# Routing and experts of a mixture-of-experts layer as one pipeline, with an accumulating scatter for the results

## What was changed

The two sweeps over the rows become one. Each chunk is normalised once, turned once and stored normalised in a new array `hn`; four chunks stay turned in `e_xT` and are the first four shared items, the other four shared items come last and reload their rows from `hn`. Choosing experts and computing places is done chunk by chunk with running ranks (`choose`, `ranks`, `place`), each expert having a region of its own in the token list, and the list is written chunk by chunk. The logits come out with tokens on partitions (48 matmuls of 8 columns a chunk in place of 12 of 512). Shared items 0 and 1 are computed between the chunks. A slot's rows are gathered from `hn`, already normalised, into two alternating buffers, and the turning of its four tiles is spread between the products of the item before. Results are scaled by their share and added to `h` in HBM by an indirect scatter with `compute_op=ALU.add`; `ys`, the resident `e_res` and the combine phase are gone. The layer norm runs beside the last four shared items and after them. The functions that are removed can be seen in the kernel above.

```diff
...
+CHUNKS = T // CHUNK
 SLOTS = (TOPK * T + E * (CHUNK - 1)) // CHUNK
-ITEMS = SHARED + SLOTS
-NL = SLOTS * ROWS
+FRONT = 4
+FIRST_BACK = FRONT + SLOTS
+ITEMS = FIRST_BACK + CHUNKS - FRONT
+
+PREPARED = [0, 1] + list(range(FRONT, CHUNKS)) + [2, 3]
+SPARE_BLOCKS = SLOTS - TOPK * T // CHUNK
+LIST_ROWS = E * T + SPARE_BLOCKS * CHUNK
...
+    def __init__(self, n, kind, parity):
+        self.n, self.kind, self.parity = n, kind, parity
+        self.s = n - FRONT
+        self.j = {"front": 0, "slot": n - (FRONT - 1), "back": SLOTS + 1}[kind]
+        self.wbuf = (parity + 1) % 2 if kind == "slot" else 0
+        self.x = n if kind == "front" else parity
+        self.tile0 = n * ROWS + (CHUNKS - FRONT) * ROWS
+
...
-        segment(i * 2 + 2, 0, [False] * 4)
-        segment(i * 2 + 3, 1, [False] * 4)
-    for n in range(SHARED - 2, SHARED + 2):
+        segment(item(n - 1), item(n), item(n + 1), item(n + 2))
+
+    first, pairs = FRONT + 3, (SLOTS - 5) // 2
+    for n in range(2, first):
         fixed(n)
-    pairs = (SLOTS - 4) // 2
     with eng.Fori(0, pairs) as i:
-        segment(i * 2 + (SHARED + 2), 0, [True] * 4)
-        segment(i * 2 + (SHARED + 3), 1, [True] * 4)
-    for n in range(SHARED + 2 + 2 * pairs, ITEMS):
+        for n in (first, first + 1):
+            segment(*[Item(i * 2 + (n + d), "slot", (n + d) % 2) for d in (-1, 0, 1, 2)])
+    for n in range(first + 2 * pairs, ITEMS):
...
+    FINISH_AT = {FIRST_BACK + 1 + n: [("back", FIRST_BACK + n), ("front", n)] for n in range(FRONT - 1)}
+
+    def finish_buffer(kind, n):
+        return raw[n % 2] if kind == "back" else yb[n % 2]
+
+    def finish_chunk(kind, n):
+        return n - SLOTS if kind == "back" else n
+
+    LAST = [("front", FRONT - 1), ("back", ITEMS - 1)]
+    FINISH_ORDER = [x for n in sorted(FINISH_AT) for x in FINISH_AT[n]] + LAST
...
+
+        def load_rows(dst, chunk, sem):
+            sp.dma_start(dst[:, :, :], h3_v[:, rows_of(chunk), :]).then_inc(sem, 16)
+
+        def load_weights(e, j):
+            if j is not None:
+                sp.wait_ge(w_lo, j * 3 - 1)
+            sp.dma_start(wraw[:, 0:W_GU], w_in[e][:, 0:W_GU] if isinstance(e, int) else
+                         w_in[bass.ds(e, 1)].rearrange("o p n -> (o p) n")[:, 0:W_GU]).then_inc(gu_landed, 16)
+            if j is not None:
+                sp.wait_ge(w_lo, j * 3)
+            sp.dma_start(wraw[:, W_GU:], w_in[e][:, W_GU:] if isinstance(e, int) else
+                         w_in[bass.ds(e, 1)].rearrange("o p n -> (o p) n")[:, W_GU:]).then_inc(dw_landed, 16)
+
+        def slot_weights(s, j):
+            load_weights(sp.value_load(owner[0:1, bass.ds(s, 1)], min_val=0, max_val=E - 1), j)
...
+        sp.wait_ge(blank, 1)
+        for x in (hn, h3):
+            sp.dma_start(x[T:T + CHUNK, :].rearrange("(p r) d -> p r d", r=ROWS), yb[1][:, :, :])\
+              .then_inc(blank_stored, 16)
+        load_rows(yb[0], 0, base_rows[0])
+        for k in range(CHUNKS):
+            sp.wait_ge(c_normed, k + 1)
+            sp.dma_start(hn_v[:, rows_of(PREPARED[k]), :], xn[k % 2][:, :, :]).then_inc(hn_stored[k % 2], 16)
+            if k + 2 < CHUNKS:
+                load_rows(raw[k % 2], PREPARED[k + 2], raw_rows[k % 2])
...
+        def store_shared(n):
+            sp.wait_ge(d_used, n * ROWS + ROWS)
+            sp.dma_start(h3_v[:, rows_of(n), :], yb[n % 2][:, :, :]).then_inc(shared_stored, 16)
+
+        store_shared(0)
+        sp.wait_ge(shared_stored, 16)
+        load_rows(yb[0], 2, base_rows[0])
+        sp.wait_ge(rt_done, 1)
+        slot_weights(0, 1)
+        sp.wait_ge(listed, 16 * TOPK * TT)
+        for s in range(SLOTS):
+            a = sp.value_load(base[0:1, s:s + 1], min_val=0, max_val=LIST_ROWS - CHUNK)
+            sp.dma_start(idx[:, s, :, :], token_list[bass.ds(a, CHUNK), :].rearrange("(p r) o -> p r o", r=ROWS))\
+              .then_inc(idx_landed[s > 1], 16)
+
...
+            if not isinstance(it.n, int):
                 return
-            load_w(it.j + 1, it.n + 1 - SHARED)
-
-        item_segments(sp, {"down": after_down, "weights": after_weights})
-        sp.wait_ge(y_stored, 16 * SLOTS)
+            if it.n == FIRST_BACK:
+                sp.wait_ge(added, 16 * ROWS * SLOTS)
+                load_rows(raw[FIRST_BACK % 2], FRONT, raw_rows[FIRST_BACK % 2])
+                load_rows(raw[1 - FIRST_BACK % 2], FRONT + 1, raw_rows[1 - FIRST_BACK % 2])
+                load_rows(yb[0], 0, base_rows[0])
+                load_rows(yb[1], 1, base_rows[1])
+            for kind, n in FINISH_AT.get(it.n, []):
+                finished(kind, n)
+
...
-        pe.sem_inc(c_lg, 1)
-
-        def tiles(ch):
-            pe.wait_ge(c_normed, ch.k + 1)
+
+        def turn_tile(x, tile, t):
+            after(pe, x_lo, tile - 1)
+            for c in range(CD):
+                mm = pe.transpose(tp[t % 2][:, c * P:(c + 1) * P], x[:, t, c * P:(c + 1) * P], ident[:, :])
+            mm.then_inc(t_ready, 1)
+
+        def tiles(k):
+            pe.wait_ge(c_normed, k + 1)
             for t in range(ROWS):
-                pe.wait_ge(c_lo, ch.k * ROWS + (t + 1))
+                turn_tile(xn[k % 2], k * ROWS + t, t)
+
+        def logits(k):
+            pe.wait_ge(x_lo, k * ROWS + ROWS)
+            after(pe, addr_ready, k - 1)
+            out_, x = route_cols(k, 0, ROWS * E), xT[prepared_x(k)]
+            for t in range(ROWS):
                 for c in range(CD):
-                    mm = pe.transpose(tp[t % 2][:, c * P:(c + 1) * P], xc[ch.parity][:, t, c * P:(c + 1) * P],
-                                      ident[:, :])
-                mm.then_inc(c_t, 1)
-
-        def logits(ch):
-            pe.wait_ge(c_lo, ch.k * ROWS + (ROWS + 2))
-            pe.wait_ge(lt_read, ch.k + 1)
+                    mm = mm3(pe, out_[:, t * E:(t + 1) * E], [y[:, c, t * P:(t + 1) * P] for y in x],
...
+        def ranks(k):
+
+            pe.wait_ge(mb_ready, k + 1)
+            earlier, total = route_cols(k, 128, ROWS * E), route_cols(k, 256, E)
+            for t in range(ROWS):
+                for u in range(t):
+                    pe.matmul(earlier[:, t * E:(t + 1) * E], tri[:, 1, :], mb[:, k, u, :], start=u == 0, stop=False)
+                pe.matmul(earlier[:, t * E:(t + 1) * E], tri[:, 0, :], mb[:, k, t, :], start=t == 0, stop=True)
+            for t in range(ROWS):
+                mm = pe.matmul(total, tri[:, 1, :], mb[:, k, t, :], start=t == 0, stop=t == ROWS - 1)
+            mm.then_inc(px_ready, 1)
...
+        def input_tile(it, t):
+            if it is None or it.kind == "front":
+                return
+            if t == 0:
+                if it.kind == "slot":
+                    pe.wait_ge(x_landed[it.parity], (it.n - (FRONT + it.parity)) * (8 * ROWS) + 16 * ROWS)
+                else:
+                    pe.wait_ge(back_landed[it.parity], ((it.n - FIRST_BACK) // 2 + 1) * 16)
+            turn_tile(xn[it.parity], it.tile0 + t, t)
+
+        def down(it, t):
+            if t == 0:
+                pe.wait_ge(a_lo, it.n * 2 + 2)
+                pe.wait_ge(w_lo, it.j * 3 + 3)
+            after(pe, d_used, it.n * ROWS + (t - 1))
             a, w = aT[it.parity], wb[it.wbuf]
-            for t in range(ROWS):
-                pe.wait_ge(d_used, it.n * 4 + (t + 1))
-                for f in range(CF):
-                    mm = mm3(pe, dn[t % 2][:, :], [y[:, f, t * P:(t + 1) * P] for y in a], [down_w(y, f) for y in w],
-                             f == 0, f == CF - 1)
-                mm.then_inc(d_ready, 1)
-
-        pe.wait_ge(rt_done, 1)
-        item_segments(pe, {"inputs": inputs, "gu": gate_up, "down": down})
+            for f in range(CF):
+                mm = mm3(pe, dn[t % 2][:, :], [y[:, f, t * P:(t + 1) * P] for y in a], [down_w(y, f) for y in w],
+                         f == 0, f == CF - 1)
+            mm.then_inc(d_ready, 1)
...
+        ranks(3)
+        gate_up(one, 1, 1)
+        tiles(6)
+        logits(5)
+        ranks(4)
+        for t in range(ROWS):
+            down(one, t)
+        tiles(7)
+        logits(6)
+        ranks(5)
+        gate_up(two, 0, 0)
+        gate_up(two, 0, 1)
+        logits(7)
+        ranks(6)
+        gate_up(two, 1, 0)
+        ranks(7)
+        gate_up(two, 1, 1)
+
+        def segment(before, it, nxt, next_but_one):
+            gate_up(it, 0, 0)
+            input_tile(nxt, 0)
+            gate_up(it, 0, 1)
+            input_tile(nxt, 1)
+            down(before, 0)
+            down(before, 1)
+            input_tile(nxt, 2)
+            down(before, 2)
+            input_tile(nxt, 3)
+            down(before, 3)
+            gate_up(it, 1, 0)
+            gate_up(it, 1, 1)
...
+        def squares(k):
+            act.wait_ge(raw_rows[k % 2], k // 2 * 16 + 16)
+            after(act, rs_done, k - 1)
             for t in range(ROWS):
-                ins = act.activation(aT[ch.parity][t // 2][:, t % 2, :],
```

(306 more changed lines are left out.)

720 lines of the change are left out of this document (266 added, 454 removed).

## What the kernel has to compute

```python
h = _rmsnorm(x, rms_weight)
ht = h.reshape(-1, d)
logits = ht @ router_w
probs = jax.nn.softmax(logits, axis=-1)
topv, topi = jax.lax.top_k(probs, K)                 # K = 2
topv = topv / jnp.sum(topv, axis=-1, keepdims=True)
w_dense = jnp.zeros((t, e), ht.dtype).at[jnp.arange(t)[:, None], topi].set(topv)
g = jnp.einsum('td,edf->tef', ht, w_gate)
u = jnp.einsum('td,edf->tef', ht, w_up)
eo = jnp.einsum('tef,efd->ted', jax.nn.silu(g) * u, w_down)
moe = jnp.einsum('te,ted->td', w_dense, eo)
sh = jax.nn.silu(ht @ sw_gate) * (ht @ sw_up) @ sw_down
out = _layernorm(x + (moe + sh).reshape(b, s, d))
```

## Baseline

| | us |
|---|---|
| median of 3 runs | 3901.45 |
| lowest, highest | 3878.38, 3906.21 |
| the profiled execution | 3913.2 |
| its span | 3911.0 |
| TensorE matmul busy | 3063.3 (78%) |
| VectorE busy | 2845.0 (73%) |
| ScalarE busy | 1667.1 (43%) |
| GpSimd busy | 1256.4 (32%) |

### Its profile

The page is one execution under the profiler, slowest core; times in us unless marked ns, Lnnn a source line. Parts: engine busy times, 40 slices in busy tenths (PEclk is TensorE's granted clock), DMA queues, the critical chain, the costliest instruction groups (busy, mean ns, idle before and its releaser), DMA issues. The chain is left out here.

```text
span 3911.0 us, 61492 instructions
## 1 busy us (share of the span) xinstructions
PE 3063.3 (78%) x18910; PEld 2653.1 (68%) x18926; DVE 2845.0 (73%) x6890; ACT 1667.1 (43%) x4316; POOL 1256.4 (32%) x1383
## 2 busy tenths in 40 slices
PE   0233599999999999999688988889895589898840
PEld 0233498888888888889477767777773477777730
DVE  8999688888878788888577777766764556666645
ACT  3323344344444343444256656554654324444412
POOL 5666333333333333333122222221211332222235
PEclk9999999999999999999878989876876899999975
DMA  2001200000000000010100000000003004454535
GB/s 83 34 32 38 72 18 17 17 19 17 17 17 17 17 17 17 17 26 18 47 17 12 22 22 11 22 11 22 11 11 113 17 1 127 166 185 153 173 111 190
DMA packets 121436, 190.97 MB, mean 49 GB/s; under 512 B 74865, under 2 KB 77554, under 8 KB 115090
## 3 DMA queue, kind: packets, MB, share of 16 engines
q1 hardware_dynamic: 106642, 147.96, 11.2%
q0 software_dynamic: 14592, 41.04, 3.8%
HBM read 131.22 MB, written 57.75 MB: 48 GB/s over the span
## 5 line engine op out<-in xcount | busy, mean ns | idle before, releaser
L818 ACT ACTIVATE prob<-prob,mx 128x128 f32<-128x128 f32 (+1 forms) x512 | 228.3, 447 | 308.9 <-DVE mx L936 308.9
L417 PE MATMUL kps<-vv,s 128*128 128x64 f32 x512 | 117.0, 423 | 306.5 <-POOL s L218 252.4
L839 POOL TENSOR_TENSOR turn<-turn 128x256 f32<-128x256 f32 x256 | 188.3, 736 | 514.7 <-DVE turn L880 514.7
L417 PEld LDWEIGHTS kps<-vv,s 128*128 128x128 f32 x512 | 111.6, 330 | 311.7 <-issue 311.7
L430 PE MATMUL proj<-xTh,wqh 128*128 128x256 f32 x1024 | 290.2, 283 | 0.0
L431 PE MATMUL proj<-xTl,wqh 128*128 128x256 f32 x1024 | 289.6, 283 | 0.0
L432 PE MATMUL proj<-xTh,wql 128*128 128x256 f32 x1024 | 289.6, 283 | 0.0
L947 DVE TENSOR_SCALAR prob<-prob,inv 128x128 f32<-128x128 f32 (+1 forms) x512 | 268.6, 564 | 9.1
L825 ACT ACTIVATE oTh<-oTp 128x256 fp32r<-128x256 f32 x256 | 98.1, 383 | 410.6 <-PE acc L432 410.6
L844 POOL TENSOR_TENSOR ql<-turn,qh 128x256 fp32r<-128x256 f32 x256 | 190.3, 743 | 224.0 <-ACT qh L798 224.0
L1301 ACT ACTIVATE b_prob<-b_prob,b_mx 128x128 f32<-128x128 f32 (+1 forms) x512 | 202.4, 445 | 86.2 <-DVE b_mx L1477 75.2
(11 more groups left out here) (362 smaller groups left out, 10902.6 us busy)
## 6 DMA issues: line engine op xcount, KB each, us to landing
e_wraw<-in_wexp SPq DMA_DIRECT2D x24, 1536.0 KB, 6.5
ys<-e_yb SPq DMA_DIRECT2D x23, 1024.0 KB, 5.3
h<-kout SPq DMA_DIRECT2D x16, 512.0 KB, 2.8
xs<-h SPq DMA_DIRECT2D x32, 256.0 KB, 3.0
res<-h SPq DMA_DIRECT2D x32, 256.0 KB, 3.4
h<-res SPq DMA_DIRECT2D x16, 512.0 KB, 3.1
b_x<-h SPq DMA_DIRECT2D x16, 512.0 KB, 3.9
h<-b_y SPq DMA_DIRECT2D x16, 512.0 KB, 3.0
```

Source lines behind the costliest of these rows:

```text
L417: mm = pe.matmul(kps[j][:, h, :], s2[j][:, h], vv[j][:, h, :], start=True, stop=True)
L818: ins = act.activation(prob[s % 2][:, a:b], prob[s % 2][:, a:b], ACT.Exp, bias=mx[:, s % 2, t:t + 1], scale=-1.0, accum_out=sums[:, s % 2, ...
L839: pool.tensor_tensor(a, a, b, ALU.add).then_inc(rope_sum, 1)
```

## Timing with the edit

The edit saved 3.3% of the run time.

The changed kernel takes 3761.65 us (median of 4 runs, 3748.26 to 3799.95) against 3903.83 us for the kernel before in the same comparison (3878.38 to 4016.56). The ratio is 0.967, 95% interval 0.957 to 0.977: it is faster by 3.3%; the ratio leaves out the one slow execution, of 4016.56 us. The median lies in the stated range of 3650 to 3790 us, 62 us above the stated 3700.

A forecast was written before the change was run, and what follows sets the result against it. The prediction took TensorE to bound the other 29 items and summed 3901 - 150 (combine) - 20 (sweep) - 50 (slots) + 10 (first slots) = 3690 us, stated as 3700 for a slower slot start; range 3650 to 3790 in 8 of 10 cases.

The forecast's parts named there:

- the combine phase: End of the expert stage: removing its 181 us stretch and leaving a tail of about 18 us gains about 150 us.
- the new tail: After the items: last down product, statistics, norm and store, claimed to take about 18 us.
- The slots: The other 29 items, bound by TensorE: hiding waits before the turning cuts the pitch from 21.7 to 19.8 us, gaining about 50.
- The merged sweep: Sweep, choice and first two shared items: merging them takes 155 us instead of some 175, gaining about 20 us.
- The first slots: Start of the slots: they may wait for the token list and its index loads, costing up to 20 us.
- The rival that was named: Slots: accumulating scatters wait for each other; at 32 us per 512 rows, 276 us lost, about 3970 us; slower: chance 0.04.

## Review

### Why the prediction was right in direction and 62 us too low

An item is a block of 512 rows; the stage has 31 of them, numbered from 0, and the start of ScalarE's silu for an item's first or second half marks its place in both traces.

**The main cause of the gain** is that the combine phase is gone. From the last silu to the end the kernel before took 161.4 us, with 64 gathers issued by GpSimd one after another while TensorE stood; the changed kernel takes 28.6 us, 132.8 us less. With half of those gathers taken out of the old kernel the same stretch took 122.0 us, 1.23 us less for each gather, so GpSimd's issue was its bound. In the new kernel 92 scatters are issued beside the slots' products, where they cost TensorE nothing: it is busy for 360 of 360 us between 3240 and 3600 us. The prediction put this term at 150 us. It was mis-sized at both ends: the old stretch held 19.6 us of the items up to the last silu, taken as 10, and the new tail takes 28.6 us, taken as 18. In that tail the last down product waits for VectorE, which does the statistics of a shared chunk first, and then runs at half clock, its matmuls 0.43 us apart:

```profile
3740.22 0.80 PE L430 MATMUL e_dn<-e_wh,e_aTh 128*128 128x512 f32 x1 [3.95 <-DVE e_raw L2268]
...
3742.51 0.63 PE L432 MATMUL e_dn<-e_wh,e_aTl 128*128 128x512 f32 x1
3742.94 0.63 PE L430 MATMUL e_dn<-e_wh,e_aTh 128*128 128x512 f32 x1
```

Some of the gain is paid back just ahead of this mark. The layer norm now runs beside the last shared items, and there TensorE waits once for reloaded rows (5.6 us) and for VectorE (4.8 us at most at a time). From item 26's first silu to item 30's second it takes 104.2 us, where four slot pitches of 18.2 us and half an item (12.7 us) would be 85.5; before it took 99.9 us.

**The slots.** The prediction held TensorE to be the bound and the waits before the turning to be what could be hidden; that is right. (It gave the waits of all items, 87.3 us, beside the slots' busy time; in the slot stretch TensorE stood for 57.4 of 490 us, 2.5 us a slot.) The pitch, the time from one slot to the next, fell from 21.7 to 18.2 us where 19.8 was forecast, and items 5 to 30 became 64.0 us shorter, against about 50 forecast for 29 items. The size was off because TensorE's busy time, 19.2 us a slot, was read as its floor. Busy time also holds the latency that ends each run: a turning matmul lasts 302 ns, but the next one starts 0.12 us behind it. The floor is the starts: a slot has 72 matmuls of 512 columns, 0.23 us apart (16.6 us), and four tiles whose turning takes 0.36 us each between two of them (1.4 us), 18.0 us together. With the turning put back in one piece the pitch was 20.45 us and the stage 43.3 us longer by its trace, so spreading it is the main cause of this part, 2.2 of 3.5 us. Of the rest, 1.1 us is the wait for normalised rows ahead of an item's first turning, and 0.3 us the lower clock in some of the old slots, both read from the traces and not shown by a run of their own. The granted clock is 0.97 over the old slots and 1.00 over the new ones; with the turning back in one piece it is 1.00 as well, though TensorE waits there. The Trainium skill ("TensorE: Matmul & The Clock Gate", "What's actually happening") has TensorE at 1.2 GHz when it has been idle and at 2.4 GHz when busy; the trace agrees for the new slots, which have no gap.

**The merged sweep: the step that failed.** The prediction expected that merging the sweep over the rows, the choice of experts and the first two shared items would save 20 us (175 to 155). It cost 6.2 us: item 2's first silu comes 173.9 us after the stage's first load, before at 167.7. Two bounds lie over each other there.

One is a loop through GpSimd, as the chain of waits shows: the list scatters of a chunk, the row scale that stands behind them in GpSimd's program, the norm that waits for it, and choice and place behind the norm on VectorE.

```profile
3053.37 1.06 POOL token_list L2079
...
3062.33 0.96 POOL token_list L2079
3063.63 1.05 POOL e_ss L2070
3064.71 2.74 DVE e_xn L2162 x4
3067.45 0.60 DVE e_aTl L2236
3068.38 0.67 DVE e_topi L2184 x5
3070.89 0.77 issue
3071.66 1.06 POOL token_list L2079
```

From one chunk's first scatter to the next's, 3053.37 to 3071.66, it is 18.3 us, of which 10.2 are scatters.

The other is TensorE. The logits now take 48 matmuls of 8 columns a chunk, each with a weight load of 128 columns, and at the lower clock they start 0.21 us apart:

```profile
3076.60 0.35 PE L430 MATMUL e_gu<-e_routerh,e_xTh 128*128 128x8 f32 x1
3076.81 0.35 PE L431 MATMUL e_gu<-e_routerl,e_xTh 128*128 128x8 f32 x1
3077.02 0.35 PE L432 MATMUL e_gu<-e_routerh,e_xTl 128*128 128x8 f32 x1
```

The granted clock is 0.50 from 3074 to 3080 us. Where it is 1.00 the same matmuls start 0.112 us apart. From the first to the last of a chunk's 48 it takes 10.0 us in the first two chunks and 6.5 to 9.0 in the others, 63.6 us for all eight; the old form had 12 matmuls a chunk. The Trainium skill ("TensorE: Matmul & The Clock Gate", "LDWEIGHTS (loading the stationary operand)") says that a weight load takes its time by the columns of the stationary operand, here 128. Its formula gives 107 ns, an estimate for the spacing; the trace agrees at the full clock (112 ns) and has twice that at the lower one (213 ns). With the row scale computed a chunk earlier item 2 came 5.1 us earlier, with a third of the logit matmuls 18.3 us earlier, with both 33.4 us, more than the sum of 23.4. So the prediction named the many narrow matmuls and the short steps, but not that the engines wait for each other in a loop, and gave the narrow matmuls too little.

**The first slots.** The prediction allowed up to 20 us for slots that wait for the list, and put 10 into its sum and 10 more into its rounding to 3700. From item 2 to item 5 it took 87.7 us in place of 61.4, and 33.1 us more than three slots of the new pitch. The first suspect was the piece of 23 index loads, which SyncE issues in one piece (1.10 us each):

```profile
3174.27 0.27 SPq L1761
3174.99 0.34 SPq L1762
3175.38 0.27 SPq L1761
```

With most of them moved behind the next weight load the wait only went elsewhere (item 6 came 4.3 us later), and with the loads in two pieces and GpSimd's wait moved as well it came just 3.7 us earlier. By the trace, most of the delay is the latency from the last token's place to the first gathered rows: the last scatter is issued at 3169.21 us and lands 5.04 us later, the first slot's index has landed at 3177, the gather of its rows by 3187, and TensorE stands for 18.4 us, having only two shared items to fill the time. No run shortened that chain by itself, so its share is read from the trace and not shown by an experiment.

**The rival that was named**, an accumulating scatter too slow to fit in a slot, did not occur: 1.6 us of GpSimd a scatter and 7.4 us to landing, four of them in a slot of 18.2 us, and no wait of TensorE on them between 3240 and 3600 us. The Trainium skill ("DMA: Bandwidth & Descriptors", "SWDGE vs HWDGE vs iDMA") says that an accumulate can only be issued from GpSimd; the trace agrees in that all 92 are issued there.

**The sum.** Forecast for the stage: -201 us. Measured in the trace: +6.2 + 26.3 - 64.0 - 132.8 = -164.3 us. The tail came out 17 us worse than forecast and the items from 5 on 18 better (25.5 pitches of 1.8 us are 46). What is missing is the start of the stage, sweep and first slots together, about 38 us worse. The other 25 us up to the 62 of the medians are in three parts: 7.7 us by which the traced execution reached the stage later, in unchanged code; 14.4 us by which the medians (142.2 us apart) differ less than the traced executions (156.6), for which no trace shows the place; and 2.8 us between 3901 us and the 3903.83 of this comparison. Two of the prediction's own sums are off a little: 3901 - 150 - 20 - 50 + 10 is 3691, and 21.7 less 19.8 is 1.9 us a slot.

### What to carry to other kernels

Before merging two phases, write down for each engine the order of its program over one step and follow it round: a small operation placed behind ten us of DMA issue on the same engine can close a loop that sets the pitch of all of them. Removing one of two overlapping bounds shows little (5.1 and 18.3 us here), removing both shows more than their sum (33.4 us). A phase that only issues indirect DMAs is worth moving beside work of TensorE, even when the transfers become more and dearer (64 at 1.0 us to 92 at 1.6 us here). What is moved beside the work may still slow it: the stretch of the last shared items, beside which the layer norm now runs, took 4.3 us longer than the same items before, and 18.7 us longer than at the slots' pitch. No run took the norm out, so that share is not shown.

Take TensorE's floor from the spacing of starts inside a run without gaps, and not from its busy share in a stretch with gaps.

### What the runs showed of the hardware that was not expected

Matmuls of 8 columns with a fresh 128-column weight load started 0.213 us apart at a granted clock of 0.50 and 0.112 us apart at 1.00, where those of 512 columns start 0.43 and 0.23 us apart: a 64th of the columns took half the time. Four transposes of 128x128 between two long matmuls cost 0.36 us, but sixteen of them in one piece took 4.2 us with their waits at the full clock, and 5.2 us on average in the kernel before. A gather of 128 rows of 2 KB and a scatter of two words a row cost GpSimd the same, 0.95 us busy and 1.27 us from start to start, so for these two the time goes by the call and not by the bytes. An accumulating scatter of 128 rows of 2 KB took 1.6 us to issue and 7.4 us to land.
